# The gate stage of a hybrid attention layer, cut in two halves at the softmax and run alternately for two single sequences

### What is the reference?

```python
def branch_stats(x):                      # per head of 32 channels
    m = x.mean(-1)
    s = jnp.sqrt(jnp.maximum(x.var(-1), 1e-06))
    return jnp.concatenate([m, s], -1)
...
gate_in = jnp.concatenate([x, branch_stats(fir_short), branch_stats(fir_long), branch_stats(delta_out), branch_stats(v)], -1)
logits = jax.nn.gelu(gate_in @ mlp_w1 + mlp_b1, approximate=False) @ mlp_w2 + mlp_b2
...
w = jax.nn.softmax(logits, -1)
o = w[..., 0:1] * fir_short + w[..., 1:2] * fir_long + w[..., 2:3] * delta_out + w[..., 3:4] * v
o = o * jax.lax.rsqrt(jnp.mean(o * o, -1, keepdims=True) + 1e-05) * o_norm_w
return o.reshape(b, l, NH * DV) @ Wo
...
x = x + _L0_attn_a_ref(_layernorm(x, axis=-1), ...)
x = x + _L0_ffn_ref(_layernorm(x, axis=-1), L0_ffn_CB, L0_ffn_SCB, L0_ffn_bias)
x = x + _L0_attn_b_ref(_layernorm(x, axis=-1), ...)
```

### What does the change do?

The stage is divided at the softmax. The first half ("weights") goes from the layer norm of x to the softmax weights, the second ("output") from the mix to the normalized input of the attention. A round is now one sequence (`PAIRED = 1`), and the loop is unrolled into nine slots: slot k holds the weights of sequence k and the output of sequence k - 1, and each engine takes steps of the two in turn, in a written order. Each half has its own buffers (`cen` and `part`, `zT` and `zT_new`, two `lg`), its own `Normer` with one sequence (`group=G`) and two PSUM banks (`gps`, `mps`), four in all. A half waits for its own semaphores of the sequence before (`over`). `Normer.vector` is split into `moments` and `normed`. The single instructions, their shapes and their number per sequence stay as they are.

```diff
+PAIRED = 1
+GATE_ROUNDS = B // PAIRED
...
+        def over(eng, signals, r):
+            if r >= 0:
+                for s in signals:
+                    eng.wait_ge(s.sem, s.at(r))
...
 # GpSimd
-            with pool.Fori(0, B // GROUP) as it:
...
+            for slot in range(GATE_ROUNDS + 1):
+                a, b = slot, slot - 1
+                if b >= 0:
+                    over(pool, output_side, b - 1)
+                    mix_firs(b)
+                if a < GATE_ROUNDS:
+                    over(pool, weights_side, a - 1)
+                    centre_v(a)
+                if b >= 0:
+                    add_bias(b)
...
 # ScalarE
+            for slot in range(GATE_ROUNDS + 1):
+                a, b = slot, slot - 1
+                if a < GATE_ROUNDS:
+                    over(act, weights_side, a - 1)
+                    NA.scalar(act, a, 0)
+                if b >= 0:
+                    over(act, output_side, b - 1)
+                    mix_squares(b)
+                if a < GATE_ROUNDS:
+                    turned_x(a)
+                    squares(a)
+                if b >= 0:
+                    mix_roots(b)
+                    turned_mix(b)
+                if a < GATE_ROUNDS:
+                    deviations(a)
+                if b >= 0:
+                    NB.scalar(act, b, 0)
+                    turned_new(b, 0)
+                if a < GATE_ROUNDS:
+                    gelus(a)
+                    exponentials(a)
+                if b >= 0:
+                    NB.scalar(act, b, 1)
+                    turned_new(b, 1)
...
 # VectorE
+            for slot in range(GATE_ROUNDS + 1):
+                a, b = slot, slot - 1
+                if a < GATE_ROUNDS:
+                    over(dve, weights_side, a - 1)
+                    NA.moments(dve, a, 0, xs(a))
+                if b >= 0:
+                    over(dve, output_side, b - 1)
+                    mixed = mix_products(b)
+                    mix_sum(b, mixed)
+                if a < GATE_ROUNDS:
+                    NA.normed(dve, a, 0, xs(a))
+                    means(a)
+                if b >= 0:
+                    mix_moments(b)
+                    mix_norm(b)
+                if a < GATE_ROUNDS:
+                    variances(a)
+                if b >= 0:
+                    add_mixed(b)
+                    NB.moments(dve, b, 0, xs(b))
+                    NB.normed(dve, b, 0, xs(b))
+                if a < GATE_ROUNDS:
+                    logits(a)
+                if b >= 0:
+                    add_ff(b)
+                    NB.moments(dve, b, 1, new_x(b))
+                if a < GATE_ROUNDS:
+                    shares(a)
+                if b >= 0:
+                    NB.normed(dve, b, 1, new_x(b))
...
 # TensorE
+            for slot in range(GATE_ROUNDS + 1):
+                a, b = slot, slot - 1
+                if a < GATE_ROUNDS:
+                    over(pe, weights_side, a - 1)
+                    turn_x(a)
+                if b >= 0:
+                    over(pe, output_side, b - 1)
+                    output(b)
+                if a < GATE_ROUNDS:
+                    hidden(a)
+                if b >= 0:
+                    ff(b)
+                if a < GATE_ROUNDS:
+                    weigh(a)
+                if b >= 0:
+                    turn_new(b)
```

More of the change, by code:

```diff
@@ L746, with __init__ @@
 class Normer:
-    def __init__(self, nc, ctx, name, norms, steps, ident, still, eps, z=None):
+    def __init__(self, nc, ctx, name, norms, steps, ident, still, eps, z=None, group=GROUP):
         def sb(part, shape):
@@ L777, in vector, with moments @@
     def vector(self, dve, it, n, xs):
+        self.moments(dve, it, n, xs)
+        self.normed(dve, it, n, xs)
+    def moments(self, dve, it, n, xs):
         nc = self.nc
-        done = [0] * GROUP
-        nc.vector.memset(self.still[:, GROUP:GROUP + 1], 0.0)
-        for s in range(GROUP):
+        done = [0] * self.group
+        nc.vector.memset(self.still[:, self.group:self.group + 1], 0.0)
+        for s in range(self.group):
             for t in range(T4):
@@ L790, in vector, with normed @@
             last.then_inc(self.aggregated.sem, 1)
-        for s in range(GROUP):
-            dve.wait_ge(self.std_ready.sem, self.std_ready.at(it, GROUP * n + s + 1))
+    def normed(self, dve, it, n, xs):
+        nc = self.nc
+        done = [0] * self.group
+        for s in range(self.group):
+            dve.wait_ge(self.std_ready.sem, self.std_ready.at(it, self.group * n + s + 1))
             done[s] = self.step(nc.vector.reciprocal(self.std[:, s], self.std[:, s]))
-        for s in range(GROUP):
+        for s in range(self.group):
             self.need(dve, it, done[s])
@@ L849, in gate_phase @@
[L849 to L859, removed]
@@ L884, in tiles @@
[L884 to L888, removed]
+        zT = sb("zT", [H, G, L])
+        cen = sb("cen", [P, G, 4, T4 * H])
+        br = sb("br", [P, G, T4, 2, 4 * NH])
+        sT = sb("sT", [32, G, L])
+        hT = sb("hT", [P, G, 2, L])
+        lgs = sb("lg", [P, 2, G, TH, 4])
+        lgm = sb("lgm", [P, G, TH])
+        ps = [[ctx.enter_context(nc.psum_tensor(f"gps{s}{i}", [P, 512], F32)) for i in range(2)] for s in range(G)]
@@ new lines, in gate_phase @@
+        part = sb("gpart", [P, G, 4, T4 * H])
+        mix = sb("mix", [P, G, T4 * H])
+        rr = sb("rr", [P, G, TH])
+        zT_new = sb("zT_new", [H, G, L])
+        oT = part[:, :, 1]
+        xb = mix.rearrange("p s (t c) -> p s t c", t=T4)
+        qs = [[ctx.enter_context(nc.psum_tensor(f"mps{s}{i}", [P, 512], F32)) for i in range(2)] for s in range(G)]
+        NA = Normer(nc, ctx, "gn", 1, 0, ident, K["still"], K["eps5"], z=hT[:, :, 0].rearrange("p s (t c) -> p s t c", t=T4), group=G)
@@ new lines, in gate_phase @@
+        NB = Normer(nc, ctx, "mn", 2, 0, ident, K["still"], K["eps5"], z=part[:, :, 0].rearrange("p s (t c) -> p s t c", t=T4), group=G)
+        pool_step = Chain(ctx.enter_context(nc.semaphore("gpool")), 0)
+        mean_ready = signal("mean_ready", G)
+        cen_ready = signal("cen_ready", 3 * G)
+        cen_v_ready = signal("cen_v_ready", G)
+        sqr_ready = signal("sqr_ready", 4 * G)
+        var4_ready = signal("var4_ready", G)
+        br_ready = signal("br_ready", G)
+        sT_ps = signal("sT_ps", G)
@@ new lines, in gate_phase @@
+        sT_ready = signal("sT_ready", G)
+        h_ps = signal("h_ps", 2 * G)
+        h_ready = signal("h_ready", 2 * G)
+        lg_ps = signal("lg_ps", G)
+        lg_ready = signal("lg_ready", G)
+        e_ready = signal("e_ready", G)
+        w_ready = signal("w_ready", G)
+        firs_mixed = signal("firs_mixed", G)
+        mix_ready = signal("mix_ready", G)
+        msq_ready = signal("msq_ready", G)
+        mvar_ready = signal("mvar_ready", G)
+        mstd = signal("gstd", G)
+        on_ready = signal("on_ready", G)
@@ new lines, in gate_phase @@
+        oT_ps = signal("oT_ps", G)
+        oT_ready = signal("oT_ready", G)
+        wo_ps = signal("wo_ps", G)
+        x_mixed = signal("x_mixed", G)
+        xb_ready = signal("xb_ready", G)
+        ff_ps = signal("ff_ps", G)
+        ff_done = signal("ff_done", G)
+        weights_side = NA.all() + [sqr_ready, cen_v_ready, br_ready, sT_ready, h_ready, lg_ready, e_ready, w_ready]
+        output_side = NB.all() + [firs_mixed, mix_ready, msq_ready, mstd, on_ready, oT_ready, x_mixed, xb_ready, ff_done]
@@ L912, in _, with mix_firs @@
         def _(pool):
-            with pool.Fori(0, B // GROUP) as it:
[L914 to L919, removed]
+            def mix_firs(r):
+                lg = lgs[:, r % 2]
+                for s in range(G):
+                    pool.wait_ge(w_ready.sem, w_ready.at(r, s + 1))
@@ L920, in _ @@
                     for j in range(2):
-                        last = nc.gpsimd.tensor_tensor(heads(cen[:, s, j]), by_head(SRCS[j], it, s), lg[:, s, :, j:j + 1].broadcast_to([P, TH, DK]), ALU.mult)
+                        last = nc.gpsimd.tensor_tensor(heads(part[:, s, j]), by_head(SRCS[j], r, s), lg[:, s, :, j:j + 1].broadcast_to([P, TH, DK]), ALU.mult)
                     last.then_inc(pool_step.sem, 1)
-                    pool.wait_ge(pool_step.sem, it * pool_step.per + pool_step.next())
@@ L924, in _ @@
[L924 to L928, removed]
+                    pool.wait_ge(pool_step.sem, pool_step.next())
@@ new lines, in mix_firs, with centre_v, add_bias @@
+                    nc.gpsimd.tensor_tensor(part[:, s, 0], part[:, s, 0], part[:, s, 1], ALU.add).then_inc(firs_mixed.sem, 1)
+            def centre_v(r):
+                for s in range(G):
+                    pool.wait_ge(mean_ready.sem, mean_ready.at(r, s + 1))
+                    nc.gpsimd.tensor_tensor(heads4(cen[:, s, 3]), by_head4(v_tok, r, s), wide4(stat(s, 0, 3)), ALU.subtract).then_inc(cen_v_ready.sem, 1)
+            def add_bias(r):
+                for s in range(G):
```

(207 more changed lines are left out.)

136 lines of the change are left out of this document (32 added, 104 removed).

### Where does the old version spend its time?

How to read it: one execution, slowest core, us unless ns; L and a number is a source line. 1 busy time by engine, 2 the same in 40 slices (tenths; PEclk the granted TensorE clock), 3 DMA queues, 4 the chain that set the end, 5 groups by cost and what they waited for, 6 DMA issues and landing times. The chain is left out here.

```text
span 1764.0 us, 46151 instructions
## 1 busy us (share of the span) xinstructions
PE 1380.0 (78%) x17288; PEld 892.5 (51%) x17288; DVE 1160.5 (66%) x2988; ACT 750.4 (43%) x1836; POOL 452.5 (26%) x539
## 2 busy tenths in 40 slices
PE   6888839743543455699899899899999999899994
PEld 3565628731341341355555555555555555555563
DVE  2777652228478563578777777777777787787765
ACT  1322301113134131365555556555555555555552
POOL 0000001102412414134134234233323423423402
PEclk9999955665666665699999999999999999999997
DMA  1000002320000000000000000000000000000001
GB/s 47 24 14 14 13 20 47 87 78 0 1 0 0 0 1 0 1 1 2 3 2 2 3 2 1 3 2 2 3 2 1 3 1 2 3 2 2 1 2 48
DMA packets 30680, 19.37 MB, mean 11 GB/s; under 512 B 18624, under 2 KB 28768, under 8 KB 30304
## 3 DMA queue, kind: packets, MB, share of 16 engines
q1 hardware_dynamic: 26304, 13.99, 3.1%
q10 hardware_dynamic: 4128, 2.10, 0.4%
HBM read 12.15 MB, written 2.10 MB: 8 GB/s over the span
## 5 line engine op out<-in xcount | busy, mean ns | idle before, releaser
L1376 ACT ACTIVATE Pm<-aps,nmx 128x128 f32<-128x128 f32 (+3 forms) x512 | 269.4, 526 | 127.8 <-DVE nmx L1456 126.8
L1292 POOL TENSOR_TENSOR fl_tok<-fl_tok,rb 128x512 f32<-128x512 f32 x128 | 162.6, 1271 | 615.6 <-DVE rb L1403 615.6
L1456 DVE TENSOR_REDUCE nmx<-aps 128x1 f32<-128x128 f32 (+3 forms) x512 | 247.1, 483 | 56.6 <-PE aps L1542 56.2
L1550 PE MATMUL aps<-ident,Pm 128*128 128x128 f32 x1280 | 242.3, 288 | 0.0
L1518 PE MATMUL aps<-wqkvT,azT 128*128 128x512 f32 x384 | 217.9, 651 | 23.3 <-DVE rb L1403 16.6
L1563 PE MATMUL aps<-PTs,fs_tok 128*64 128x128 f32 x2560 | 196.1, 283 | 8.5 <-ACT PTs L1351 8.1
L1563 PEld LDWEIGHTS aps<-PTs,fs_tok 128*64 128x64 f32 x2560 | 137.3, 137 | 110.9 <-issue 67.1
L1427 DVE COPY PTs<-aps 128x128 f32<-128x128 f32 (+2 forms) x384 | 159.8, 416 | 14.0 <-PE aps L1550 13.6
L1550 PEld LDWEIGHTS aps<-ident,Pm 128*128 128x128 f32 x1280 | 139.3, 142 | 44.7 <-issue 41.6
L1398 DVE TENSOR_TENSOR fl_tok<-aps,rope 128x512 f32<-128x512 f32 x128 | 87.7, 685 | 93.0 <-ACT sqb L1330 93.0
L1330 ACT ACTIVATE sqb<-aps 128x512 f32<-128x512 f32 x128 | 76.3, 596 | 144.8 <-PE aps L1518 143.7
(11 more groups left out here) (236 smaller groups left out, 2393.6 us busy)
## 6 DMA issues: line engine op xcount, KB each, us to landing
band<-in_fir_z SPq DMA_DIRECT2D x8, 512.0 KB, 4.2
out_x<-v_tok ACTq DMA_DIRECT2D x2, 1024.0 KB, 5.1
wqkvT<-in_wqkvT SPq DMA_DIRECT2D x1, 1536.0 KB, 6.8
v_tok<-in_x SPq DMA_DIRECT2D x2, 512.0 KB, 4.1
fs_tok<-in_x SPq DMA_DIRECT2D x2, 512.0 KB, 4.8
x_all<-vrev SPq DMA_DIRECT2D x4, 256.0 KB, 3.2
x_all<-vrev SPq DMA_DIRECT2D x4, 192.0 KB, 3.6
woT<-in_woT SPq DMA_DIRECT2D x1, 512.0 KB, 7.6
```

Of the source, the lines that this page charges most:

```text
L1292: nc.gpsimd.tensor_tensor(ra[:, n], ra[:, n], rb[:, n % 2], ALU.add).then_inc(add_done.sem, 1)
L1376: nc.scalar.activation(Pm[:, u % 4, 0:w], bank(u)[:, 0:w], ACT.Exp, bias=nmx[:, u % 4:u % 4 + 1], accum_out=rs[:, g % 2, a, i:i + 1]).then ...
L1456: nc.vector.tensor_reduce(nmx[:, u % 4:u % 4 + 1], bank(u)[:, 0:w], AX.X, ALU.max, negate=True).then_inc(max_done.sem, 1)
L1550: last = nc.tensor.transpose(PT_BANK[u % 2][:, j * P:(j + 1) * P], Pm[:, u % 4, j * P:(j + 1) * P], ident[:])
```

### What were the times without the change?

| | before |
|---|---|
| time, median of 3 runs | 1774.3 us (1767.88 to 1784.71) |
| the profiled execution, time / span | 1766.19 us / 1764.0 us |
| mean granted TensorE clock, share of full speed | 0.863 |
| TensorE busy over the span | 1380.0 us (78%) |
| VectorE busy | 1160.5 us (66%) |
| ScalarE busy | 750.4 us (43%) |
| GpSimd busy | 452.5 us (26%) |
| second round of the gate stage, 528 to 657 us: VectorE / TensorE / ScalarE / GpSimd busy | 89.35 / 58.05 / 38.79 / 34.00 us of 129 |

### What happened to the run time?

The kernel now needs 4.6% more time.

| | before | after |
|---|---|---|
| time, median of 4 runs | 1775.35 us (1767.88 to 1784.71) | 1857.72 us (1851.71 to 1860.89) |
| ratio to before, 95% interval | | 1.0458 (1.041 to 1.0505) |
| span of the profiled execution | 1764.0 us | 1858.9 us |
| gate stage: first VectorE step to the end of the last copy | 399.74 to 656.44 = 256.7 us | 404.09 to 739.87 = 335.8 us |
| VectorE / TensorE busy in the stage | 178.7 / 116.5 us | 190.2 / 168.9 us |

The kernel became slower by 82 us, 4.6%. The stage that was changed takes 79.1 us more, which is nearly all of it. (The two profiled spans differ by 94.9 us: the stage also began 4.4 us later, and the code behind it, which is the same, took 1119.0 us instead of 1107.6. Over the profiled executions of this study that part lies between 1107.6 and 1119.0 us, so medians and the stage's own length are compared here.)

What follows compares the result with a forecast made beforehand. VectorE was taken to set the gate stage's pace, with hand-over waits added: seven full slots of 35.8 us (251) plus about 52 for the ends gave 303 against 257, 46 us more, so 1820 us, 1788 to 1854 in 8 of 10 cases.

Steps and rivals of the forecast that it cites:

- Slower, since the halves of a single sequence cannot fill each other's waits: Gate stage: with one sequence a half, every hand-over is paid whole in each slot; 46 us more, slower by over 1% 0.79.
- VectorE has nothing else placed between the output half's normalization and the logits: Full slot: VectorE stands idle from the output half's normalized output to the weights half's logits, 8.0 us per slot.
- That gap is 8.0 us: VectorE's idle time before the logits: transposes and copy 1.9, gelu's table load 1.3, two gelus 1.4, logit product 3.4, in series.
- The 3.4 us for the logit product: Last link of the chain before the logits, on TensorE: 3.4 us, read from the spacing of its consumers.
- A full slot takes 35.8 us: Gate stage, one slot with both halves: 22.3 + 8.0 + 1.5 + 1.5 + 2.5 = 35.8 us.
- VectorE's busy time, taken as 22.3 us: VectorE's work for one sequence in the gate stage, claimed unchanged by the change: 22.3 us.
- the other waits, taken as 5.5 us in three terms: Full slot: copy at the slot's start 1.5, mix's root on ScalarE 1.5, latency of some fifteen dependent steps 2.5, estimated.
- The first and last slot together take 52 us: Both ends of the gate stage, where one sequence is alone: about 52 us together.
- The stage takes 303 us, the kernel 1820: Gate stage: seven full slots, 251 us, plus about 52 make 303 against 257; whole kernel 1820 us.
- The rival, a slot of 25 us with VectorE nearly always at work: Gate stage: VectorE nearly always finds the other sequence's work; stage 227 us, kernel 1744; faster by over 1% 0.10.
- A table load of 1.3 us in the gap: ScalarE, behind the output half's copy and ahead of the gelus: the gelu's table load, 1.3 us.

### Why was the prediction right in direction and too low in size?

The main cause: with one sequence a round, every chain of hand-overs between the engines is paid for each of the eight sequences instead of once for four, and TensorE, busy 21 of 41 us a slot, stays at its half clock (0.50, 1.2 GHz) for the whole stage. With the one number changed from one sequence to two, the same alternation took 250.2 us instead of 335.8 for the stage and 1768.0 us instead of 1857.7 for the kernel. With one sequence and products added only to raise the clock, the stage took 294.3 us: about half of its loss of 79.1 us is the clock, and 37.6 us of loss stayed at a mean clock (0.76) above that of the kernel before (0.63).

In what follows, the weights half runs from the layer norm of x to the softmax weights, the output half from the mix to the normalized input of the attention, and a full slot holds the weights half of one sequence and the output half of the one before.

- *Slower, since the halves of a single sequence cannot fill each other's waits.* Right. VectorE was busy 23.6 us of a 40.7 us slot. With the halves placed one after the other the stage took 402.5 us, so the alternation itself gained 66.7 us; the loss of 145.8 us is that of going from four sequences to one, the half clock included. The Trainium skill, "Perfetto Trace Analysis", section Optimization Strategy, says that interleaving regimes with different most-contended engines may help. Here 402.5 against 335.8 us agrees with it for the alternation alone.
- *VectorE has nothing else placed between the output half's normalization and the logits.* Right: moving three of its later steps (3.3 us a slot) into that wait took the kernel from 1857.7 to 1831.9 us.
- *That gap is 8.0 us: transposes and copy 1.9, table load 1.3, gelus 1.4, logit product 3.4.* This is the term that was mis-sized. The four pieces measured 1.8, 1.3, 1.3 and 3.6 us and are right, but the gap measured 11.8. The chain was started at the end of the normalization, as if TensorE were free then. It was still working on the weights half's hidden products for 3.8 us, a piece that the sum left out. Those had taken 3.0 us a sequence at a granted clock of 0.99 with four sequences in a row; alone they took 6.0 us at 0.50. With products added only to keep TensorE busy, they took 3.2 us, ended 1.1 us after the normalization, and the gap was 7.0 us. The 3.4 us for the logit product held up because the row it was read from lies in a stretch of the kernel before that itself ran at 0.50 (584 to 598 us).
- *A full slot takes 35.8 us.* It took 40.7. The gap explains 3.8 us of the difference. VectorE's busy time, taken as 22.3 us, was 23.6, and the other waits, taken as 5.5 us in three terms, came to 5.2 in others: 1.4 for the mix's projection, 1.2 for GpSimd's half of the mix, 0.8 each for the mix's root and the copy at the slot's start (both taken as 1.5), 0.4 for a root of the norm, 0.6 in small gaps (taken as 2.5, for which no row was given). That the two totals nearly agree is luck.
- *The first and last slot together take 52 us.* They took 25.6 + 27.7 = 53.3 us; the 52 had no working behind it.
- *The stage takes 303 us, the kernel 1820.* It took 335.8 and 1857.7 us. Six of the seven full slots took 40.7 us and the first of them 38.5, together 282.5 us instead of 251; those 31.5 us and 1.3 at the two ends are the whole error in the stage. The range's upper end, 1854 us, was just missed.
- *The rival, a slot of 25 us with VectorE nearly always at work,* did not come about with one sequence. With two sequences a round, a full slot took 56.8 us, 28.4 a sequence.
- *A table load of 1.3 us in the gap.* Right: of the 25 loads of 1.28 us in the stage after (8 before), only the gelu's stands in that chain, eight times; the exponential's ran while ScalarE waited for the logits.

### What carries over to other kernels?

Before splitting a stage to overlap its halves, ask what the batch size pays for: a chain through several engines costs its length once per batch, and interleaving hides only what is placed inside it in program order. When summing a chain, begin each link when its engine is free in its own order, if that is later than its input. And take a TensorE duration together with the granted clock of the stretch it was read in: cutting a batch can move the same products from the full to the half clock, here 3.0 to 6.0 us.

### What did the runs show of the hardware that was not expected?

- Extra work made the kernel faster: 80 products whose result nobody reads (640 instead of 480 TensorE instructions in the stage) raised the mean clock of the stage from 0.50 to 0.76 and shortened it by 41.5 us.
- TensorE was busy 21.1 of 40.7 us in a slot, without any pause for 7.1 us (531.08 to 538.19), and the granted clock stayed at 0.50. In a full slot with two sequences a round it was busy from 531.0 us on with pauses of at most 0.94 us, and the clock stood at 1.00 from 535 to 544 us. In the kernel before, the clock fell from 1.00 to 0.50 between 582 and 584 us, while TensorE went without a pause from the hidden products to the logit products. So pauses alone do not say when the clock rises or falls; what does was not tested here.
- After the change, the subtractions of the means on VectorE took 0.69 us, but one in each sequence took 1.54 us while GpSimd worked on its own subtraction (1.46 us). Before, twelve such steps in a row on VectorE kept 0.69 us, and it was GpSimd that waited: its first subtraction of a round took 8.2 us (549.13 to 557.30) and ended 0.9 us after the last of the twelve, and the next three took 1.04 us each. The Trainium skill, "GPSIMD Engine Reference", section 1 (Specifications), says that the two share their SBUF interfaces and contend where a VectorE instruction has two SBUF inputs. These rows agree, and show that either side can be the one that waits.
